# Order of the score passes in a two-attention token tower: maxima's passes moved within odd steps, results made by GpSimd, and another order on the way into the second attention

## The edit

In odd steps of the first attention `b_job` goes ahead of `m_job` and `c_job`; in even steps it stays behind them. The second half of a projection (`A_AT`) moves from step 2 to step 4, `d_job` and `recip` (`D_AT`) from step 4 to step 2, the two halves of `low_w` from step 3 to steps 5 and 6, `high_w` from step 2 to 4. The products of all units but the last are made by GpSimd, ahead of its sum of step 6 of the next unit, in place of VectorE. Into the second attention: the first pair of heads is loaded after two stores in place of three, the second one after three in place of four; the memset of the ones in `V2` goes ahead of GpSimd's 16 normalisations of `Y`; four of the second sequence's tiles of queries and keys (8 to 11) are made before the first maxima pass, and the other twelve tiles are spread over the first 12 blocks with the V tiles first; TensorE waits for the memset only ahead of `m2_job(0)`.

```diff
--- before.py
+++ after.py
@@ -158,8 +158,8 @@
         W2l = [QK[:, 6 * S + 6 * C:6 * S + 9 * C], W2LC[:, 0:3 * C]]
         HS = [HH] + [PA[:, i * S:(i + 1) * S].bitcast(F32R) for i in (0, 2, 4)]
         LS = [LL] + [PA[:, i * S:(i + 1) * S].bitcast(F32R) for i in (1, 3, 5)]
-        Q2J = [("Q", n) for n in range(8)] + [("V", t) for t in range(KB)] + [("Q", n) for n in range(8, 16)] + \
-            [("V", t) for t in range(KB, TB)]
+        Q2J = [("Q", n) for n in range(8)] + [("V", t) for t in range(KB)] + [("Q", n) for n in range(8, 12)] + \
+            [("V", t) for t in range(KB, TB)] + [("Q", n) for n in range(12, 16)]
         Q2_NO = {key: k for k, key in enumerate(Q2J)}
         M2 = [(m, b) for b in range(B) for m in (0, 2, 1, 3)]
 
@@ -316,9 +316,10 @@
         NU = len(UNITS)
         WG = 4
         LEAD = 2
-        A_AT = {0: 0, 2: 1}
-        D_AT = 4
+        A_AT = {0: 0, 4: 1}
+        D_AT = 2
         LAST = 4
+        OUT_AT = 6
 
         RING1 = [("M", 0)]
         AUXJ = [("A", u, h) for u in range(2) for h in range(2)]
@@ -462,14 +463,15 @@
                     sp.dma_start(image[:, at:at + D2, :].rearrange("h d s -> d h s"), part[n % 4][0:MROW].bitcast(F32))\
                         .then_inc(q2_stored[n % 4], 16)
             sp.wait_ge(img_init, 32)
-            for n in range(3):
+            for n in range(2):
                 store_parts(n)
             for i in range(2):
                 sp.wait_ge(q2_stored[i], 48)
             load_pair(0)
+            store_parts(2)
+            load_pair(1)
             store_parts(3)
-            for u in range(1, 3):
-                load_pair(u)
+            load_pair(2)
             for n in range(4, 8):
                 store_parts(n)
             for i in range(4):
@@ -564,8 +566,22 @@
             pool.wait_ge(ht_ready, 1)
             ones_rows(2)
 
+            def outputs(u):
+                b, p, odd = UNITS[u]
+                pool.wait_ge(o_copied, u + 1)
+                pool.wait_ge(rec_spread, 128 * (u + 1))
+                for lo in range(2):
+                    half = lo if odd == 0 else 1 - lo
+                    rows_ = slice(D1 * lo, D1 * lo + D1)
+                    nc.gpsimd.tensor_tensor(OT[rows_, b, p, half, :], ORAW[rows_, :], REC[rows_, :], ALU.mult)\
+                        .then_inc(ot_done, 1)
+
             for u in range(NU):
                 for i in range(1, KB if u < NU - 1 else LAST):
+                    if i == OUT_AT and u > 0:
+                        pool.wait_ge(psum_step, 7 * u + i - 1)
+                        outputs(u - 1)
+                        pool.wait_ge(ot_done, 2 * u)
                     pool.wait_ge(exp1_done, KB * u + i + 1)
                     g = KB * u + i
                     if i == 1:
@@ -576,6 +592,9 @@
                         pool.wait_ge(psum_step, 7 * u + i - 1)
                         nc.gpsimd.tensor_tensor(psum_of(u), prob(g), psum_of(u), ALU.add).then_inc(psum_step, 1)
 
+            pool.wait_ge(psum_step, 7 * (NU - 1) + LAST - 1)
+            outputs(NU - 2)
+            pool.wait_ge(ot_done, 2 * NU - 2)
             pool.wait_ge(ring1_ready, len(RING1))
             pool.wait_ge(w_loaded, 16)
             for i in range(2):
@@ -589,13 +608,13 @@
                     nc.gpsimd.tensor_tensor(low[part], raw[part], new[part], ALU.subtract).then_inc(w2_done, 1)
 
             x_work(1, 3)
+            pool.wait_ge(tr_done, 8)
+            nc.gpsimd.memset(V2[:, :, :, :, D2:V2W], 1.0).then_inc(consts, 1)
             pool.wait_ge(rs_ready, 12)
             for t in range(TB):
                 nc.gpsimd.tensor_scalar(Y[:, t, :], HT[:, t, :], MV[:, 3, t, 0:1], RS[:, 2, t:t + 1], ALU.subtract, ALU.mult)\
                     .then_inc(y_normed, 1)
             pool.wait_ge(y_normed, TB)
-            pool.wait_ge(tr_done, 8)
-            nc.gpsimd.memset(V2[:, :, :, :, D2:V2W], 1.0).then_inc(consts, 1)
             pool.wait_ge(q2_high, 16 + TB)
             nc.gpsimd.memset(BIG[0:QB, 10880:11392], 1.0).then_inc(consts, 1)
             pool.wait_ge(consts, 10 + 2)
@@ -733,7 +752,7 @@
                         high(u + 2, A_AT[i])
                     if i == 0 and u > 0:
                         copy_o(u - 1)
-                    if i == 2 and (u + 3) % WG == 0 and u + 3 < NU:
+                    if i == 4 and (u + 3) % WG == 0 and u + 3 < NU:
                         high_w((u + 3) // WG)
             copy_o(NU - 1)
             layer_norms(1)
@@ -929,11 +948,10 @@
                                                         in1=bias[:, 1, 0:ch], op0=ALU.mult, op1=ALU.add))
                 dve.wait_ge(dve_step, cnt[0])
 
-            def low_w(nth):
-                for r in range(2):
-                    dve.wait_ge(wh_done, nth + 1)
-                    nc.vector.tensor_tensor(WL[:, r, :, :], WRAW[:, r, :, :], WH[:, r, :, :].bitcast(F32), ALU.subtract)\
-                        .then_inc(wl_done, 1)
+            def low_w(nth, r):
+                dve.wait_ge(wh_done, nth + 1)
+                nc.vector.tensor_tensor(WL[:, r, :, :], WRAW[:, r, :, :], WH[:, r, :, :].bitcast(F32), ALU.subtract)\
+                    .then_inc(wl_done, 1)
 
             def low(u, h):
 
@@ -966,7 +984,8 @@
                     dve.wait_ge(rec_spread, 128 * u)
                 nc.vector.reciprocal(RQ[:, :], AUX[:, 0:2 * P]).then_inc(rec_done, 1)
 
-            def outputs(u):
+            def last_outputs():
+                u = NU - 1
                 b, p, odd = UNITS[u]
                 dve.wait_ge(o_copied, u + 1)
                 dve.wait_ge(rec_spread, 128 * (u + 1))
@@ -976,7 +995,8 @@
                     nc.vector.tensor_tensor(OT[rows_, b, p, half, :], ORAW[rows_, :], REC[rows_, :], ALU.mult)\
                         .then_inc(ot_done, 1)
 
-            low_w(0)
+            for r in range(2):
+                low_w(0, r)
             for u in range(2):
                 for h in range(2):
                     low(u, h)
@@ -994,20 +1014,16 @@
                         row_max(w)
                         if w % KB == KB - 1:
                             split_max(w // KB)
-                    if i == 0 and u >= 2:
-                        outputs(u - 2)
                     if i in A_AT and u + 2 < NU:
                         low(u + 2, A_AT[i])
-                    if i == 3 and (u + 3) % WG == 0 and u + 3 < NU:
-                        low_w((u + 3) // WG)
+                    if i in (5, 6) and (u + 3) % WG == 0 and u + 3 < NU:
+                        low_w((u + 3) // WG, i - 5)
                     if i == D_AT and u > 0:
                         recip(u - 1)
-            outputs(NU - 2)
-
             def before1(j, g):
                 if (j, g) == (3, 1):
                     recip(NU - 1)
-                    outputs(NU - 1)
+                    last_outputs()
                     nc.vector.tensor_copy(identR, identF[:, :]).then_inc(ident_ready, 1)
                     nc.vector.memset(MZ[:, :, :, 0:2], 0.0).then_inc(ident_ready, 1)
                 for t in range(4 * g, 4 * g + 4):
@@ -1032,7 +1048,7 @@
                 nc.vector.scalar_tensor_tensor(out=LS[n // 2 % 4][0:MROW, cols], in0=q2_bank(n),
                                                scalar=0.25 if m < 2 else 1.0, in1=HS[n // 2 % 4][0:MROW, cols].bitcast(F32),
                                                op0=ALU.mult, op1=ALU.subtract).then_inc(q2_low, 1)
-            for n in range(8):
+            for n in range(12):
                 part_low(n)
                 if n == 3:
                     x_low(1, 3)
@@ -1075,8 +1091,8 @@
 
             for w in range(BJOBS):
                 row_max2(w)
-                if w < 8:
-                    part_low(8 + w)
+                if 8 <= w < 12:
+                    part_low(4 + w)
                 if w % 16 == 15:
                     split_max2(w // 16)
                 if w == 155:
@@ -1306,13 +1322,15 @@
             pe.wait_ge(v_copied, 2 * TB)
             for u in range(NU):
                 for i in range(KB):
+                    w = KB * (u + 1) + i + LEAD
+                    if i % 2 == 1 and w < KB * NU:
+                        b_job(w)
                     if i == KB - 1 and u + 1 < NU:
                         m_job(u + 1)
                     c_job(u, i)
                     if i in A_AT and u + 2 < NU:
                         a_job(u + 2, A_AT[i])
-                    w = KB * (u + 1) + i + LEAD
-                    if w < KB * NU:
+                    if i % 2 == 0 and w < KB * NU:
                         b_job(w)
                     if i % 2 == 0 and KB * u + i > 0:
                         v, j = (u, i - 2) if i else (u - 1, KB - 2)
@@ -1465,16 +1483,18 @@
                                    start=(g == 0), stop=(g == 1))
                 mm.then_inc(proj_ready, 1)
 
-            pe.wait_ge(consts, 10 + 1)
+            for n in range(8, 12):
+                q2_tile(n)
             pe.wait_ge(q2_low, 8)
             for w in range(AHEAD):
```

(7 more changed lines are left out.)

## What the kernel has to compute

```python
h = tok(x, mask)                                  # convolutions of one-hot ids, layer norm
# first attention: 12 heads of 64
q, k, v = heads(layernorm(h) @ qkv_w.T + qkv_b)   # each (B, 12, 1024, 64)
a = softmax(q @ k.T / 8)
h = h + (a @ v) @ proj_w.T + proj_b
# second block: 12 heads of 16, then an MLP (192 -> 768 -> 192)
x = layernorm(h)
# batch 0: _ln with its own gamma and beta, one branch with all heads
# batch 1: sum over 3 branches, weighted by gumbel_weights, that keep 12, 6 and 4 heads
#          and 192, 96 and 64 output channels
x = x + attn_branch(_ln(x))                       # softmax(q @ k.T * 16 ** -0.5) @ v, then projection
x = x + mlp_branch(_ln(x))                        # gelu
h = h + x
```

## Baseline

| | |
|---|---|
| time, median of 3 runs | 1255.79 us (1254.89 to 1256.45) |
| the profiled execution's own time | 1254.26 us |
| its span in the profile | 1252.2 us |
| PE busy | 1076.8 us (86%) |
| DVE busy | 816.2 us (65%) |
| ACT busy | 629.4 us (50%) |
| POOL busy | 484.4 us (39%) |
| chain that ended last, by engine | PE 65%, DVE 23%, ACT 5%, issue 3% |

### Its profile

One profiled execution on the slowest core, in us unless ns is written; L12 is line 12 of the kernel. 1 busy time (PEld: TensorE's weight loads), 2 busy tenths in 40 slices (PEclk: granted clock), 3 DMA queues, 4 the chain that ended last, 5 costly groups with the idle time before them and its releaser, 6 DMA issues.

```text
span 1252.2 us, 14748 instructions
## 1 busy us (share of the span) xinstructions
PE 1076.8 (86%) x5540; PEld 619.6 (49%) x5540; DVE 816.2 (65%) x1192; ACT 629.4 (50%) x769; POOL 484.4 (39%) x244
## 2 busy tenths in 40 slices
PE   2557999999999999989999975998888888957998
PEld 2446545545545555445554674533333333336888
DVE  4754677787687777787766354878888887625000
ACT  2344545544555455445544314257777766835333
POOL 3130767667757766766677226140000000004200
PEclk9889999999999999999999987979999999987999
DMA  5934111111211111212111005702112111000000
GB/s 138 124 89 147 34 43 39 55 47 31 67 26 51 54 38 44 59 28 57 27 50 26 9 28 192 237 1 74 42 40 74 40 39 39 10 24 1 26 14 13
DMA packets 45314, 68.11 MB, mean 54 GB/s; under 512 B 11238, under 2 KB 32041, under 8 KB 45017
## 3 DMA queue, kind: packets, MB, share of 16 engines
q1 hardware_dynamic: 32700, 60.89, 18.3%
q10 hardware_dynamic: 12544, 6.29, 1.7%
HBM read 26.15 MB, written 20.45 MB: 37 GB/s over the span
## 4 chain that ended last, share of the span: by engine, by line
PE 65%; DVE 23%; ACT 5%; issue 3%; SPq 2%; POOL 1%; DMA 1%; ACTq 0%; DVEq 0%; POOLq 0%
PE PS L1286 13%; PE PS L1237 7%; PE PS L1445 7%; DVE MC L1047 6%; DVE MC L954 6%; PE PS L1395 6%; PE PS L1271 5%; PE PS L1205 4%; PE PS L1272 4%; PE PS L1553 4%; DVE RQ L967 3%; PE PS L1516 3%; PE PS L1340 2%; DVE WL L935 2%; PE PS L1172 1%
## 5 line engine op out<-in xcount | busy, mean ns | idle before, releaser
L577 POOL TENSOR_TENSOR PA<-PA 128x1024 f32<-128x1024 f32 x140 | 332.1, 2372 | 101.0 <-ACT PA L730 91.6
L954 DVE TENSOR_REDUCE MC<-PS 128x1 f32<-128x1024 f32 x192 | 233.4, 1216 | 134.0 <-PE PS L1237 133.3
L730 ACT ACTIVATE PA<-PS 128x1024 f32<-128x1024 f32 x192 | 196.7, 1026 | 179.8 <-PE PS L1272 179.7
L1047 DVE TENSOR_REDUCE MC<-PS 128x1 f32<-128x512 f32 x384 | 238.2, 682 | 48.9 <-PE PS L1395 48.7
L790 ACT ACTIVATE PA<-PS 128x1024 f32<-128x1024 f32 x192 | 194.4, 1024 | 62.6 <-PE PS L1431 60.8
L1286 PE MATMUL PS<-PA,V 128*64 128x512 f32 x768 | 186.2, 605 | 0.4 <-ACT DRO L712 0.3
L1395 PE MATMUL PS<-QK 64*128 64x512 f32 x384 | 142.6, 463 | 39.8 <-DVE MC L1047 27.9
L1271 PE MATMUL PS<-QK 128*128 128x512 f32 x384 | 161.0, 419 | 0.2 <-ACT QK L705 0.2
L1237 PE MATMUL PS<-QK 128*128 128x512 f32 x384 | 128.1, 415 | 37.1 <-DVE MC L954 37.1
L1272 PE MATMUL PS<-QK 128*128 128x512 f32 x384 | 152.0, 396 | 0.0
L540 POOL COPY BIG<-BIG 128x256 f32<-128x256 f32 x12 | 4.8, 400 | 352.3 <-ACT BIG L664 352.3
(11 more groups left out here) (165 smaller groups left out, 1359.1 us busy)
## 6 DMA issues: line engine op xcount, KB each, us to landing
QK<-QK SPq DMA_DIRECT2D x48, 256.0 KB, 2.9
VD<-BIG ACTq DMA_DIRECT2D x16, 384.0 KB, 3.3
V<-VD SPq DMA_DIRECT2D x12, 512.0 KB, 3.9
DRO<-RQ SPq DMA_DIRECT2D x192, 32.0 KB, 1.8
QK<-QI SPq DMA_DIRECT2D x12, 512.0 KB, 3.8
QK<-KI SPq DMA_DIRECT2D x12, 512.0 KB, 4.7
KI<-PA SPq DMA_DIRECT2D x12, 384.0 KB, 5.1
QI<-QK SPq DMA_DIRECT2D x6, 384.0 KB, 4.0
```

The costliest lines, as they stand in the source:

```text
L577: nc.gpsimd.tensor_tensor(psum_of(u), prob(g), psum_of(u), ALU.add).then_inc(psum_step, 1)
L730: nc.scalar.activation(prob(g).rearrange("p (x n) -> p x n", x=2), slot(k), ACT.Exp, scale=D1 ** -0.5)\
L954: nc.vector.tensor_reduce(MC[:, u % 2, i:i + 1], B1, AX.XY, ALU.max, negate=True).then_inc(rowmax, 1)
L1047: nc.vector.tensor_reduce(MC2[:, n % 2, i, e, hh:hh + 1], PS[:, (2 * w + e) % 3, :], AX.X, ALU.max)\
```

## Measured

The kernel now needs 3.2% less time.

The kernel after takes 1215.02 us (median of 4 runs, 1213.60 to 1220.41) against 1255.60 us before in the same comparison: a ratio of 0.9681 (95% interval 0.9653 to 0.9709), 40.6 us less. The profiled execution took 1220.41 us at a mean granted clock of 0.953, with a span of 1218.6 us; the others took 1213.60 to 1215.97 us.

A forecast was written before the change was run, and what follows sets the result against it. The prediction took TensorE to bound the first attention; 0.27 us a unit, 6.5 us in all, plus 9 us on the way into the second attention, about 15.5 us, gave 1240 us, range 1225 to 1251.

The forecast's parts named there:

- with the pass first in odd steps TensorE's waits for the maximum, 1.5 us a unit, can nearly all go: First attention: two score passes or the product with V would part any two maxima passes, removing nearly all 17.6 us per 300 us.
- the next unit's scores wait about 0.5 us for the row that ScalarE writes: First attention, after the small matmuls: scores stand ready about 0.5 us before ScalarE's row of maxima, giving back part of the gain.
- VectorE's copy of the maxima stays at 1.74 us and holds up the maximum of step 6: First attention: the 1.74 us copy beside GpSimd's sums delays that maximum, as step 7's pass comes an estimated 1 us earlier.
- the feared side: First attention: GpSimd's fuller queue holds VectorE's copies longer; with the late projection, 1 us more a unit, about 1265 us; slower 0.06.
- in five units the weights' subtractions come behind it: First attention, five units: the weights' two subtractions follow VectorE's copy of the maxima; counted within the net 0.27 us a unit.
- GpSimd's products and sums fit in a unit: First attention: GpSimd has room in each unit for the products as well as its sums; no separate size given.
- 9 us on the way into the second attention: Into the second attention: 6.5 us from an earlier first maxima pass, 2.4 us from four low parts leaving VectorE's chain of maxima.
- The feared other side: First attention: the projection's moved second half reaches its copy by DMA only at step 6; with longer copies, about 1265 us; slower 0.06.

## Review

### Why the forecast had the right sign and less than half the size

The forecast was 1240 us, from 6.5 us in the first attention and 9 us on the way into the second. Measured were 1215.0 us against 1255.6 us: 33.7 us from the first attention (from the first to the last of the units' small matmuls, the ones that bring the maxima into the queries, 568.4 us became 534.7 us) and about 6.5 us from the way into the second. The term that failed is the first: an estimated 0.27 us for each of the 24 units. An ordinary unit gave 1.0 us and each of five long ones 3.3 us. The main cause of the measured outcome is that in every unit of the first attention TensorE no longer waits for VectorE's row maxima: ordinary units went from 24.27 to 23.27 us, and the five in which VectorE also subtracts the weights from about 26.55 to 23.27 us. That took three parts of the change together: the order of the passes, the products on GpSimd, and the new steps of the reciprocals, projections and subtractions inside a unit. The idle time is that of TensorE ahead of the maxima's passes, from the page of each run's profile:

```
parts of the change in the first attention     ordinary unit   idle time    kernel
none (the kernel before)                       24.27 us        37.1 us      1255.6 us
the order alone                                25.19 us        36.7 us      1265.8 us
order and products, not the steps              24.98 us        36.9 us      1251.4 us *
order and steps, not the products              24.58 us        27.5 us      1240.2 us *
products and steps, not the order              24.00 us        26.0 us      1233.0 us *
all (the kernel after)                         23.27 us         6.5 us      1215.0 us *
* with the change's way into the second attention
```

- Step "with the pass first in odd steps TensorE's waits for the maximum, 1.5 us a unit, can nearly all go": they went, but not by the step that was given for it. The order alone left 36.7 of 37.1 us and made the kernel slower, so that the sign of the forecast came out right by parts of the change to which it gave no gain, and in that by luck.
- Step "the next unit's scores wait about 0.5 us for the row that ScalarE writes": right. From the small matmuls to these scores 1.82 us pass; the small matmuls and the one score pass in between need 1.36 us (0.43 and 0.93, by starts in the same trace), so 0.46 us go to waiting and starting again.
- Step "VectorE's copy of the maxima stays at 1.74 us and holds up the maximum of step 6": this failed. The copy had been taken for slow in itself beside GpSimd. It isn't slower, it waits for the end of GpSimd's instruction: before, in 17 of the 24 units the first of the two copies lasted 1.74 us and ended 0.05 us after a sum did. So its price depends on where it falls. After the change it ends 0.3 us before GpSimd's sum starts, in nearly every unit, and takes 0.20 us. Where only the order was changed it fell 0.2 us behind the start of a sum, took 2.2 us, and cost 1.02 us a unit, as a run showed that had the same order and GpSimd's sums cut from 1024 to 64 columns: copies of 0.20 us, units of 24.17 us in place of 25.19 us. There the feared side, GpSimd holding VectorE's copies longer, did come. The Trainium skill, SBUF — State Buffer, section "SBUF: two separate sides", calls the port pair of VectorE and GpSimd "an exclusive lock, not a bandwidth split", held for the whole instruction, for VectorE operations with two inputs from SBUF among others. The traces agree: before, the copies (two SBUF inputs) lasted 0.20 or up to 2.26 us beside sums that read SBUF, while the projections' low parts, with one of their inputs from PSUM, have a mean of 751 ns before and after.
- Step "in five units the weights' subtractions come behind it", with no gain seen there: this failed. The five units were 26.55 us long where an ordinary one had 24.27 us, 11.4 us in all, and the change took all of it; which is two fifths of the 27.2 us missed in the first attention. Before, each of the two subtractions waited out a sum of GpSimd, 4.55 us for both; after, they take 0.42 and 1.25 us. With the ordinary unit's 1.0 us the five gave 16.4 us; the other 18 distances gave 17.3 us. These units lost their extra also in the run with the order alone (where the two take 0.76 us together) and in the one with all but the order, so either edit moves the subtractions to a place where they do no harm.
- Step "GpSimd's products and sums fit in a unit": right, and it left out the other half, what leaving VectorE is worth. In the new order the maximum of step 1 is needed two score passes later, and two products of 0.70 us ahead of it are a wait of TensorE of 1.05 us. With them back on VectorE units took 24.58 us, 1.31 us more, and the kernel 25 us more; the one unit of that run that has no products to make yet took 23.27 us.
- What moving the reciprocals to step 2 does wasn't priced at all. With the reciprocals (1.76 us) in step 4 they stand ahead of the maximum of step 5, the pass of step 6 waits 0.56 us, the copies fall behind the start of a sum, and the pass of step 7 waits 0.91 us. With the order and the products changed and these steps as before, units took 24.98 us, 1.71 us more than with all of it. In step 2, with the second half of a projection in step 4 behind them, VectorE has caught up before the next pass needs it. The projection, moved out of step 2, is by the traces what had hidden the products. So the steps and the products need each other: the products' move is worth 0.21 us a unit with the old steps and 1.31 us with the new ones.
- Step "9 us on the way into the second attention": right in kind, a third too much. The first maxima pass starts 5.4 us earlier (forecast 6.5), as the second load of the first pair took 5.8 us to land where about 3.2 us were estimated, though it was issued 4.3 us after the start of the V tiles and not 5.8 us as before. The stretch from there to the second attention's first small matmuls is 1.1 us shorter (forecast 2.4) in the run with this part of the change alone. In that stretch GpSimd's additions of the biases now fall on VectorE's copies of the maxima: 3.31 us where it was 0.23 us. This part of the change alone gave 1248.78 us against 1255.98 us.
- The feared other side, the second projection reaching its copy by DMA too late in step 6, showed in no unit: all distances but the first and the last are 23.27 us within 0.05 us, and the copies did not become longer in the kernel after.

The ordinary unit could have been had from the trace before: 24.27 us, less about 1.6 us of waits and refilling by the starts in one such unit, plus 0.46 us, is 23.1 us. The forecast had put the copy's wait on top again. The sum without it holds only where the steps and the products are moved too.

The effects of the three parts don't add up, and which of the moved steps matters most beside the reciprocals wasn't tried: they were put back only together.

### What to carry to other kernels

A small VectorE copy that lasts microseconds is one that waits, here for GpSimd's running instruction; before pricing it in a new order, find out at what time it will be issued against that instruction, and don't carry its old duration over. When passes through one buffer are spread evenly, whatever the engine between two of them does besides (products, reciprocals) comes onto the path, at a place that can be read from the list of what stands ahead of each maximum; look at the whole round, as an order that is good with these moved away can be slower with them in place. A unit that repeats 24 times is best checked by its length, one number that repeats to within some 0.05 us and moves with every edit.

### What was unexpected of the hardware

The wait of VectorE for GpSimd shows as duration of VectorE's instruction and not as idle time: in the kernel before a copy of 128x8 elements lasted 0.20 us or up to 2.26 us, and in the kernel after a difference of 128x16 elements 3.31 us beside an addition of 128x1536 elements on GpSimd. VectorE's busy time fell from 816.2 to 738.3 us, and not by less work alone: the copies of the maxima, the same 48 before and after, went from 47.6 to 9.4 us. The 46 products that moved had been 33.2 us.

The granted clock on the way into the second attention differed between kernels whose program is the same there. In the stretch from the first maxima pass to the first small matmuls it was 0.80 to 0.83 in four runs with that program (34.3 to 34.5 us) and 0.65 in the profiled execution after (41.3 us), where TensorE ran at half speed, 1.2 GHz, from about 746.5 to 763.7 us (0.50 from 750 to 760 us, the V tiles' matmuls 0.21 us apart and not 0.11 us), after having run at 2.4 GHz (1.00) from 734.6 to 743.8 us and having been idle for 1.0 us. In the run with only this part of the change, idle for 1.09 us at the same place, it was 1.00 for the first 20 us of the stretch. What made it fall there and not in the other runs stays open. Ten executions of that run's kernel took 1247.4 to 1249.0 us (six) or 1255.2 to 1255.9 us (four); such a fall would be of that size, but only one of the six was profiled, so that this is the reason is not shown.
